# Variances and routing logits as streamed products in four column groups, turned back by VectorE

### Which function is being tuned?

```python
def _layernorm(x, axis=-1, eps=1e-05):
    m = jnp.mean(x, axis=axis, keepdims=True)
    v = jnp.var(x, axis=axis, keepdims=True)
    return (x - m) / jnp.sqrt(v + eps)

def _L1_ffn_ref(x, Wg, We, be):          # E = 8 experts, cap = n // E
    router_logits = h @ Wg
    probs = jax.nn.softmax(router_logits, axis=1)
    best = jnp.argmax(probs, axis=1)
    ...
x = x + _L0_attn_b_ref(_layernorm(x), ...)
x = x + _L0_ffn_ref(_layernorm(x), ...)
x = x + _L1_attn_a_ref(_layernorm(x), ...)
x = x + _L1_ffn_ref(_layernorm(x), ...)
x = x + _L1_attn_b_ref(_layernorm(x), ...)
x = x + _L1_ffn_ref(_layernorm(x), ...)
```

### Which lines change?

The variance of a token was the product of its tile of squares (stationary, 128x128) with one column of 1/128 (moving), and its logits the product of its normalized tile with the 128x8 routing weights, one product for each of four or eight tiles. Now the 32 columns of 1/128, or the routing weights, are stationary and the tokens stream: four products, one for each column group g, over tokens 32g to 32g+31 of all tiles. The result lies with tokens along the free axis; VectorE transposes it in 32x32 blocks into `tall`, and the instructions behind it read `tall`. The variance product now waits for all chunks' squares first. The step is used seven times for variances (five with eight tiles, two with four) and five times for logits (three and two).

```diff
+        tall = scr[:, 5 * S:5 * S + 256].rearrange("p (t j) -> p t j", j=32)
...
+                def columns(v, t0, tiles, g):
+
+                    return v[:, P * t0:P * (t0 + tiles)].rearrange("p (t g j) -> p t g j", g=4, j=32)[:, :, g, :]
+
...
                     if name in ("var1", "var2"):
                         fill(r, FILL["var1"])
-                        for t in range(tiles):
-                            if t % 4 == 0:
-                                pe.wait_ge(c_square, squares(r, name) + t // 4 + 1)
-                            at = P * (t0 + t)
-                            ins = mm(wide[:, k, t:t + 1], sq[:, at:at + P], meanw[:, 0:1])
+                        pe.wait_ge(c_square, squares(r, name) + len(chunks))
+                        for g in range(4):
+                            ins = mm(wide[32 * g:32 * g + 32, k, 0:32 * tiles], meanw[:, 0:32], columns(sq, t0, tiles, g))
...
                     if name == "logits":
                         fill(r, FILL["logits"])
                         pe.wait_ge(mx_read, m_index[r, "norm1"] + 1)
-                        for t in range(tiles):
-                            ins = mm(wide[:, k, t * E:(t + 1) * E], xnt(t0 + t), wgs[:, :])
+                        for g in range(4):
+                            ins = mm(wide[32 * g:32 * g + E, k, 0:32 * tiles], wgs[:, :],
+                                     columns(xp[:, b, HALF:HALF + S], t0 % KT, tiles, g))
...
+                    def turned(n):
+                        return tall[:, 0:n, :].rearrange("p t j -> p (t j)")
+
...
                     if name in ("var1", "var2"):
-                        nc.vector.tensor_scalar(lns[:, 0, ts], wide[:, k, 0:tiles], LN_EPS, None, ALU.add).then_inc(mx_read, 1)
+                        d(nc.vector.transpose(turned(tiles), wide[:, k, 0:32 * tiles]))
+                        nc.vector.tensor_scalar(lns[:, 0, ts], tall[:, 0:tiles, 0], LN_EPS, None, ALU.add).then_inc(mx_read, 1)
...
                     if name == "logits":
-                        logits = wide[:, k, 0:tiles * E].rearrange("p (t e) -> p t e", e=E)
+                        d(nc.vector.transpose(turned(tiles), wide[:, k, 0:32 * tiles]))
+                        logits = tall[:, 0:tiles, 0:E]
                         d(nc.vector.tensor_reduce(small(0), logits, AX.X, ALU.max))
```

### Where does the old version spend its time?

The page is one execution under the profiler, slowest core; times in us unless marked ns, Lnnn a source line. Parts: engine busy times, 40 slices in busy tenths (PEclk is TensorE's granted clock), DMA queues, the critical chain, the costliest instruction groups (busy, mean ns, idle before and its releaser), DMA issues.

```text
span 1092.1 us, 32508 instructions
## 1 busy us (share of the span) xinstructions
PE 997.3 (91%) x13437; PEld 459.5 (42%) x13437; DVE 832.2 (76%) x1023; ACT 727.6 (67%) x1469; POOL 165.0 (15%) x438
## 2 busy tenths in 40 slices
PE   6799999779768999999999999999999999999997
PEld 2445545433333344444444444344434444443443
DVE  4545654256755999999979799978879997899932
ACT  3513445347332699999767699957669986697780
POOL 8200101016100000000112210010221001010100
PEclk8789989879887999999999999989999999999999
DMA  3753532100027122310000025300003520010000
GB/s 106 205 181 87 109 90 71 54 1 1 1 80 211 39 68 58 69 35 18 26 10 15 23 71 135 88 12 13 15 21 106 125 64 13 12 37 27 13 28 23
DMA packets 60387, 64.48 MB, mean 59 GB/s; under 512 B 17424, under 2 KB 39184, under 8 KB 60112
## 3 DMA queue, kind: packets, MB, share of 16 engines
q1 hardware_dynamic: 60240, 62.40, 21.6%
HBM read 27.06 MB, written 35.32 MB: 57 GB/s over the span
## 4 chain that ended last, share of the span: by engine, by line
DVE 54%; PE 34%; issue 5%; DMA 3%; ACT 2%; SPq 1%; POOLq 0%; POOL 0%; DVEq 0%; ACTq 0%
DVE nmf L1672 45%; PE wide L691 23%; PE bank L691 11%; DVE xcsq L1443 1%; DVE xp L1443 1%; DMA x<-xT 1%; DVE big L1821 1%; DVE xcsq L1452 1%; ACT scr L1202 1%; DMA KQs<-mw_dram 1%; SPq L446 1%; DVE res L1443 1%; DVE nmt L1611 1%; ACT L1202 0%; DVE big L1443 0%
## 5 line engine op out<-in xcount | busy, mean ns | idle before, releaser
L1672 DVE TENSOR_REDUCE nmf<-wide 128x1 f32<-128x1024 f32 x512 | 590.9, 1217 | 34.5 <-PE wide L691 34.1
L1202 ACT ACTIVATE big<-wide 128x512 f32<-128x512 f32 x683 | 391.3, 601 | 94.1 <-PE wide L691 82.6
L691 PE MATMUL wide<-big,KQs 48*128 48x512 bf16 (+1 forms) x1376 | 354.4, 348 | 3.7 <-DVE nmf L1672 2.1
L691 PE MATMUL bank<-big,V 128*9 128x128 f32 x8192 | 326.2, 278 | 11.9
L691 PEld LDWEIGHTS bank<-big,V 128*9 128x9 f32 x8192 | 177.7, 90 | 236.6 <-ACT big L1202 192.1
L691 PE MATMUL wide<-KQs,big 50*128 50x512 bf16 (+1 forms) x1035 | 270.2, 327 | 0.0
L1202 ACT ACTIVATE big<-bank 128x512 f32<-128x512 f32 (+1 forms) x469 | 231.8, 514 | 49.8 <-PE bank L691 44.5
L691 PE MATMUL bank<-KQs,big 50*128 50x512 bf16 x341 | 132.3, 388 | 0.0
L1202 ACT ACTIVATE scr<-wide 128x380 f32<-128x380 f32 (+3 forms) x128 | 61.3, 486 | 82.8 <-PE wide L691 71.7
L620 POOL CAST nms<-nmf 128x4 bf16<-128x4 f32 x128 | 23.9, 187 | 605.9 <-DVE nmf L1672 605.9
L691 PEld LDWEIGHTS wide<-KQs,big 50*128 50x128 bf16 x1035 | 69.8, 95 | 104.9 <-ACT big L1202 52.9
(11 more groups left out here) (214 smaller groups left out, 813.6 us busy)
## 6 DMA issues: line engine op xcount, KB each, us to landing
o_dram<-big SPq DMA_DIRECT2D x128, 64.0 KB
big<-kf_dram SPq DMA_DIRECT2D x32, 200.0 KB
kf_dram<-scr SPq DMA_DIRECT2D x24, 256.0 KB, 3.7
qf_dram<-scr SPq DMA_DIRECT2D x24, 256.0 KB, 3.9
KQs<-qf_dram SPq DMA_DIRECT2D x32, 192.0 KB
ow_dram<-scr SPq DMA_DIRECT2D x32, 142.5 KB
big<-kw_dram SPq DMA_DIRECT2D x16, 275.0 KB
kw_dram<-scr SPq DMA_DIRECT2D x12, 352.0 KB, 5.9
```

The costliest lines, as they stand in the source:

```text
L691: return nc.tensor.matmul(o, l, r, start=start, stop=stop, **kw)
L1202: return nc.scalar.activation(o, i, f, **kw)
L1672: nc.vector.tensor_reduce(nmf[:, i % 4, c:c + 1], wide[:, k:k + 2, :].rearrange("p g c -> p (g c)"), AX.X, ALU.max, negate=True).then_inc( ...
```

### What were the times without the change?

| | before |
|---|---|
| median of three runs | 1089.73 us |
| the profiled execution: time, span | 1093.83 us, 1092.1 us |
| TensorE (PE) busy | 997.3 us, 91% |
| VectorE (DVE) busy | 832.2 us, 76% |
| ScalarE (ACT) busy | 727.6 us, 67% |
| chain that ended last, by engine | DVE 54%, PE 34%, issue 5%, DMA 3% |
| mean granted TensorE clock | 0.943 |

### What was predicted before the run?

TensorE was taken to set the pace where variances and logits form; 14 us saved there less 4 us for VectorE made 10 net, plus 1.5 us for the clock: 1089.7 - 11.5, about 1078 us, range 1070 to 1085.5 us.

### Faster or slower?

The edit saved 1.8% of the run time.

The changed kernel took 1071.2 us (median of four runs, 1069.15 to 1072.97) against 1089.62 us: a ratio of 0.9823, 95% interval 0.9801 to 0.9845, so 18.4 us less. Timed once more beside other runs of the kernel before it took 1068.26 us against 1091.18 us, ratio 0.979, interval 0.977 to 0.981, 22.9 us less. The two profiled executions are 24.7 us apart by their spans, more than either pair of medians.

What follows compares the result with a forecast made beforehand.

Steps and rivals of the forecast that it cites:

- TensorE sets the pace in the stretches of the chain: Where variances and logits are formed, TensorE bounds the kernel, so TensorE time removed should mostly come off the end.
- 14 us less of TensorE time: Variance and logits steps: eight large steps save 1.4 us each, four small ones 0.7 us, 14 us of TensorE.
- The column groups do overlap: Against the strongest slower case: column groups fed 32-column pieces do not overlap, nothing saved, 1095 us; chance of slower 0.06.
- 4 us charged for VectorE: Twelve added transpositions, 4.6 us, and about 0.5 us of waits, partly hidden in idle time: 4 us charged.
- 1.5 us for the clock: Dense products in place of narrow ones may keep TensorE's granted clock full more often: 1.5 us more gain.

### Why was the forecast right, and where its sum was not?

The kernel became faster by 18.4 us, to 1071.2 us, and by 22.9 us when it was timed again. Two things made it so: the streamed products hold TensorE for 14 us less, of which 11.4 us reached the end; and the falls of TensorE's clock to 1.2 GHz that followed the narrow products (one or eight moving columns against a fresh 128x128 stationary tile each) are gone, which was worth 10.9 us in the profiled pair. That pair lies 24.7 us apart, more than the medians; with the 11.4 us taken off these, some 7 and 11.5 us are left for the clock (an estimate). The forecast was 1078 us, 1070 to 1085.5: side and mechanism right, time inside the range, the clock's term much too small. The gain was put at 11.5 us, and that the time fell inside the range was in part luck: it lies 1.2 us above the lower end, and the second timing, 1068.26 us, lies 1.7 us below it.

**TensorE sets the pace in the stretches of the chain: right.** The trace before had VectorE at 33 of 40 us there. With 512-column filler products ahead of each streamed step, giving the removed TensorE time back, the changed kernel went from 1071.2 to 1082.2 us.

**14 us less of TensorE time: right.** The eight large steps (eight tiles of 128 tokens each) went from 1.87 to 0.46 us each; the forecast had 1.95 and 0.55 us, both slightly too long, which cancels. The narrow groups were busy for 20.5 us and the streamed ones for 6.8. The column groups do overlap: a 512-column f32 product of the same chain takes 0.99 us, so four of 256 columns one after the other would be about 2 us, and they take 0.46. The Trainium skill, in TensorEngine Tiling (Array Packing), section When to Use Tiling, pairs just this swap of the stationary and the streamed operand, for a right-hand side of 32 columns, with fourfold column tiling. With that factor the trace agrees: 2 us over 0.46 is about four.

Why the narrow products were slow is in the trace too: weight loading was busy for 1.86 of the 1.87 us for which the step held TensorE. The Trainium skill (TensorE: Matmul & The Clock Gate, section LDWEIGHTS) has a load cost its columns over 1.2 in ns, 107 ns for 128; the trace shows 0.117 us a pass (1.87 us for sixteen), slightly more.

**4 us charged for VectorE: about right.** The transpositions take 4.6 us, 0.42 and 0.44 us for 256 columns as estimated (0.43). When each was done twice, the stretches that hold them grew by 3.4 us in sum. The timed medians (1069.99 against 1071.2 us) hid that behind a difference in clock, most of it ahead of the stretches that changed (39.3 against 47.8 us lost there in the traces). After the change VectorE is at work nearly throughout such a stretch, as its maxima, the transposition and the small add fill 4.10 of the 4.18 us from the variance step to the norm step; that is why 14 us of TensorE became 11.4, a loss of 2.6 us where the forecast took off 4. The 11.4 us is the sum over the changed stretches at full clock: 3 x 1.33 and 3 x 1.16 us for the large first variances and logits, 1.3 for the small steps, and 2 x 1.33 for the second variances, whose full-clock time before (6.65 us) is taken by analogy with the first, as both had half clock in the trace. The kernel with wide products between the narrow ones bears this out: there the way from the mean step to the second norm step took 16.55 us at full clock, 16.92 with the 0.37 us of its shorter hold, and 18.38 us in the kernel before, so the first of these falls cost 1.46 us (1.44 by analogy). The forecast had 10 us in place of 11.4.

**1.5 us for the clock: the step that failed.** The forecast had read a granted clock of 0.91 in one stretch and did not look where it fell; the size, 1.5 us, was worked out from no row. The clock fell to 0.50 in or within 1.2 us behind six of eight large narrow steps, for 3.4 to 6.8 us each time, and stretched the way to the next step by 1.50, 1.44, 2.63, 2.73, 1.10 and 1.50 us: 10.9 us. The changed kernel has no such fall behind its streamed steps. That the narrow products are the cause, and not the time for which they hold TensorE, was shown in the kernel before with every second narrow product replaced by a wide filler (128x512, bf16), which leaves half of the tiles with their neighbour's variance and logits: it took 1075.76 us against 1091.18, with the clock full behind all twelve steps. Of those 15.4 us, 3.7 are a shorter hold. With 512-column fillers ahead of the streamed products a large step held TensorE for 2.07 us, longer than the narrow products, and no fall followed either. From the other side, with only the variances streamed and the logits left narrow, the falls stayed behind two of the three large logits steps (6.68 us to the next projection, as before, against 5.18 at full clock) and were gone behind all variances; that kernel took 1074.49 us. Over the timed runs the clock lost (span times one minus the mean granted clock) was 57.8 us before, 45.1 with the filler and 45.8 with the change. Inside the chains of the first profiled pair, 1 us by 1 us, it was 16.4 us before and 2.1 after.

The clock's share of the gain is not constant. The kernel before lost 50.9 to 62.3 us of clock and took 1084.55 to 1095.11 us in the same runs; so the change measured as 18.4 us in one comparison and 22.9 in another. Most of the lost clock lies ahead of the first of the changed steps, where the kernels are the same: 46.1 of 62.5 us in the trace before, 47.8 of 49.9 us after. What stays open is where the line runs: with narrow products as filler for three quarters of each step and streamed products behind them, the profiled execution had falls behind four of the eight large steps, but the timed runs lost no more clock than with the 512-column filler (44.3 against 45.9 us) and took 1081.07 against 1082.2 us. Why such products are followed by the lower clock is open too.

### What carries over to other kernels?

Where a product has one or eight moving columns and a fresh stationary tile each time, swap the operands, stream the many and pack the column groups; the transpositions that put the result back took 4.6 us of VectorE here, against 14 us of TensorE saved. Before forecasting a change on TensorE, look at the granted clock in windows of 1 us and see what stood ahead of each fall: work that leaves may take the fall with it. And where the clock makes totals differ by several microseconds from run to run, compare two traces from step to step: here nearly all unchanged stretches agreed to 0.03 us, and 3.4 us of added VectorE work was plain in them while the medians showed nothing.

### What did the runs show of the hardware?

- Narrow f32 products (128x128 stationary, one or eight columns moving), 1.87 us of them in a row, were followed by a granted clock of 0.50 in eight of the eleven large steps of the two kernels that had them unmixed (the kernel before and the one with only the variances changed), though TensorE counted as busy for 0.91 and 1.00 us in the two windows of 1 us around the fall shown above. With wide products between them, or streamed column groups in their place, none of the large steps was followed by it; with 1.43 us of them ahead of streamed products, four of eight were. They are not its only occasion: in the chain of the kernel before it also fell at 994.2 us, 1.9 us after TensorE had stood idle for 1.26 us. The clock took only two levels, 1.00 and 0.50; where a window of 1 us shows between them, it is read as having changed inside it. The Trainium skill has the same two levels, 2.4 and 1.2 GHz (TensorE: Matmul & The Clock Gate, section What's actually happening).
- Wide and narrow products in turn overlap: a pair took 0.35 us, where a wide one took 0.23 us in a row of seven and a narrow one 0.234 us in a row of eight. The weight load of the first narrow product began together with the wide one (both at 723.68 us), and weight loading was busy for 1.37 of the 1.50 us of the step.
- VectorE transposes 128x256 f32 out of PSUM in 0.42 to 0.45 us, 128x128 in 0.29 to 0.32.
